# Peeks of 512 keys in two alternating PSUM banks in the attention heads of an eight-core kernel

### What is the reference?

```python
helical = jnp.einsum('bhpsc,bhptc->bhst', qn, kn) / p
dot = jnp.einsum('bshd,bthd->bhst', qh, kh) / math.sqrt(hd)
attn = jax.nn.softmax(alpha * dot + (1.0 - alpha) * helical, axis=-1)
out = jnp.einsum('bhst,bthd->bshd', attn, vh).reshape(b, s, e)
```

### What does the change do?

A peek is one matmul of 512 keys instead of two of 1024 keys in all. There are 16 peeks a head instead of 8. `peek` keeps its two banks, but a peek fills one, `g % 2`, and waits for the reading of the peek two before it. Each step makes two peeks, one behind each half of the scores (two score matmuls). VectorE takes a maximum over 512 for each. Before the first scores, 28 peeks go through six banks (two of `peek`, four of `scores`).

```diff
-        PEEKS = QT * 2
-        PEEK_PLACES = 3
+        PEEK_PARTS = T // BLK
+        PEEKS = QT * PEEK_PARTS
+        PEEK_PLACES = 6
+        PEEKS_OF_STEP = 2
         AHEAD = 3
-        LEAD = 2 * PEEKS - 2
+        LEAD = 2 * PEEKS - 2 * PEEKS_OF_STEP
...
-            return peek[:] if g >= LEAD or g % PEEK_PLACES == 0 else scores[:, g % PEEK_PLACES - 1]
+            if g >= LEAD or g % PEEK_PLACES < 2:
+                return peek[:, g % 2]
+            return scores[:, (g % PEEK_PLACES - 2) // 2, g % 2]
...
-                    before = PEEK_PLACES if g < LEAD else 1
+                    before = PEEK_PLACES if g < LEAD else 2
                     if g >= before:
                         pe.wait_ge(peek_read, g - before + 1)
-                    for j in range(2):
-                        mm = nc.tensor.matmul(place[:, j], q[0:MAX_ROW, slot, 0, tile * P:(tile + 1) * P], k[0:MAX_ROW, slot, 0, tokens(part * 2 + j)],
-                                              start=True, stop=True)
-                    mm.then_inc(peek_ready, 1)
+                    nc.tensor.matmul(place, q[0:MAX_ROW, slot, 0, tile * P:(tile + 1) * P], k[0:MAX_ROW, slot, 0, tokens(part)],
+                                     start=True, stop=True).then_inc(peek_ready, 1)
...
                 for t in range(TOTAL):
                     head, step = divmod(t, STEPS)
-                    if t + AHEAD < TOTAL:
-                        score(t + AHEAD)
-                    if step == TURN_AT and head + 1 < HEADS:
-                        turn_shifts(head + 1)
-                    if t + LEAD < TOTAL_PEEKS:
-                        peek_scores(t + LEAD)
+                    for j in range(2):
+                        if t + AHEAD < TOTAL:
+                            score(t + AHEAD, j)
+                        if step == TURN_AT and j == 0 and head + 1 < HEADS:
+                            turn_shifts(head + 1)
+                        if PEEKS_OF_STEP * t + j + LEAD < TOTAL_PEEKS:
+                            peek_scores(PEEKS_OF_STEP * t + j + LEAD)
                     if t % PAIR == PAIR - 1:
                         weigh(t // PAIR)
...
-                    nc.vector.tensor_reduce(maxima[:, tile, part:part + 1], flat(peek_place(g)), AX.X, ALU.max).then_inc(peek_read, 1)
+                    nc.vector.tensor_reduce(maxima[:, tile, part:part + 1], peek_place(g), AX.X, ALU.max).then_inc(peek_read, 1)
...
                 for t in range(TOTAL):
                     head, step = divmod(t, STEPS)
-                    if t + LEAD < TOTAL_PEEKS:
-                        read_peek(t + LEAD)
-                        if (t + LEAD) % PEEKS == PEEKS - 1:
-                            shifts((t + LEAD) // PEEKS)
+                    for g in range(PEEKS_OF_STEP * t + LEAD, PEEKS_OF_STEP * (t + 1) + LEAD):
+                        if g < TOTAL_PEEKS:
+                            read_peek(g)
+                            if g % PEEKS == PEEKS - 1:
+                                shifts(g // PEEKS)
```

More of the change, by code:

```diff
@@ L1185, in head_attention @@
         probs = s.sb("probs", [P, PROBS, 2, OWN])
-        maxima = s.sb("maxima", [P, QT, 2])
+        maxima = s.sb("maxima", [P, QT, PEEK_PARTS])
         tile_max = s.sb("tile_max", [P, QT])
@@ L1261, in peek_scores @@
                     slot = head % SLOTS
-                    tile, part = divmod(number, 2)
+                    tile, part = divmod(number, PEEK_PARTS)
                     if number == 0:
@@ L1280, in turn_shifts, with score @@
                     nc.tensor.transpose(out[0:QT, head % 2, 0:P], tile_max[:], c["identity"][:]).then_inc(shift_turned, 1)
-                def score(t):
+                def score(t, j):
                     head, step = divmod(t, STEPS)
                     slot = head % SLOTS
-                    if step == 0:
+                    if step == 0 and j == 0:
                         pe.wait_ge(shift_stored, (head + 1) * 16)
-                    if t >= 2:
+                    if t >= 2 and j == 0:
                         pe.wait_ge(probs_ready, t - 1)
[L1290 to L1295, removed]
+                    tile = step * 2 + j
+                    for number, rows in ((1, P), (0, MAX_ROW + 1)):
+                        mm = nc.tensor.matmul(scores[:, t % 2, j], k[0:rows, slot, number, tile * P:(tile + 1) * P], q[0:rows, slot, number],
+                                              start=number == 1, stop=number == 0)
+                    if j == 1:
+                        mm.then_inc(scores_ready, 1)
                 def v_columns(head, tile):
@@ L1319, in _ @@
                 for t in range(AHEAD):
-                    score(t)
+                    for j in range(2):
+                        score(t, j)
                 for t in range(TOTAL):
                     head, step = divmod(t, STEPS)
-                    if t + AHEAD < TOTAL:
-                        score(t + AHEAD)
-                    if step == TURN_AT and head + 1 < HEADS:
-                        turn_shifts(head + 1)
-                    if t + LEAD < TOTAL_PEEKS:
-                        peek_scores(t + LEAD)
+                    for j in range(2):
+                        if t + AHEAD < TOTAL:
[4 more added lines that the diff above has]
+                            peek_scores(PEEKS_OF_STEP * t + j + LEAD)
                     if t % PAIR == PAIR - 1:
@@ L1349, in _ @@
                 copy_out(HEADS - 1)
-            def flat(tile):
-                return tile.rearrange("p j n -> p (j n)")
             @block.vector
```

### Where does the old version spend its time?

How to read it: one execution, slowest core, us unless ns; L and a number is a source line. 1 busy time by engine, 2 the same in 40 slices (tenths; PEclk the granted TensorE clock), 3 DMA queues, 4 the chain that set the end, 5 groups by cost and what they waited for, 6 DMA issues and landing times. The chain is left out here.

```text
span 1355.4 us, 31735 instructions; the slowest of 8 cores (1338.6 to 1355.4 us)
## 1 busy us (share of the span) xinstructions
PE 998.9 (74%) x13868; PEld 499.9 (37%) x13868; DVE 652.0 (48%) x1104; ACT 570.4 (42%) x825; POOL 242.6 (18%) x227
## 2 busy tenths in 40 slices
PE   5789923338778777777677888999278898889546
PEld 2333312237667676764232233442022222222111
DVE  4435972344134251113644533969765555555223
ACT  4466764322323212114446634447325454554322
POOL 0000520323222121110001121727400000000002
PEclk9789965555555555556987999999669999999877
DMA  4014004540321202030101001000143333330120
GB/s 130 2 33 156 0 10 83 86 81 21 54 56 34 43 4 50 5 81 2 62 5 35 0 0 47 13 1 0 38 106 92 89 89 80 89 86 28 53 73 16
DMA packets 106722, 65.50 MB, mean 48 GB/s; under 512 B 75552, under 2 KB 91440, under 8 KB 105904
## 3 DMA queue, kind: packets, MB, share of 16 engines
q1 hardware_dynamic: 106064, 63.36, 19.6%
q0 software_dynamic: 512, 0.02, 0.0%
HBM read 29.89 MB, written 13.77 MB: 32 GB/s over the span
## 5 line engine op out<-in xcount | busy, mean ns | idle before, releaser
L1362 DVE TENSOR_REDUCE att_heads_maxima<-att_heads_peek 128x1 f32<-128x1024 f32 x119 | 145.7, 1224 | 114.5 <-PE att_heads_peek L1271 114.5
L1346 ACT ACTIVATE att_heads_probs<-att_heads_scores 128x1024 f32<-128x1024 f32 x128 | 130.5, 1024 | 156.1 <-PE att_heads_scores L1293 156.1
L1293 PE MATMUL att_heads_scores<-att_heads_q,att_heads_k 128*128 128x512 f16 (+1 forms) x512 | 134.1, 386 | 2.4 <-DVE att_heads_maxima L1362 2.4
L2302 DVE TENSOR_TENSOR delta_scan_state<-delta_scan_work,delta_scan_decays 128x64 f32<-128x64 f32 x127 | 28.5, 224 | 222.2 <-PE delta_scan_work L2054 221.9
L2154 ACT ACTIVATE delta_scan_halves<-delta_scan_work,delta_scan_parity 128x64 f32<-128x64 f32 x128 | 33.3, 311 | 219.9 <-PE delta_scan_work L2067 219.9
L1271 PE MATMUL att_heads_peek<-att_heads_k,att_heads_q 112*128 112x512 f16 x238 | 73.2, 389 | 51.2 <-DVE att_heads_maxima L1362 26.0
L2035 PE MATMUL delta_scan_work<-delta_scan_uw,delta_scan_movers 32*32 32x32 f32 x2048 | 89.3, 240 | 7.2 <-issue 7.2
L2035 PEld LDWEIGHTS delta_scan_work<-delta_scan_uw,delta_scan_movers 32*32 32x32 f32 x2048 | 89.8, 145 | 11.6 <-issue 8.7
L2037 PE MATMUL delta_scan_work<-delta_scan_movers,delta_scan_uw 32*32 32x64 f32 x1024 | 88.6, 298 | 3.9 <-issue 3.9
L2028 PE MATMUL delta_scan_work<-delta_scan_movers,delta_scan_uw 32*32 32x128 f32 x1024 | 75.2, 413 | 17.2 <-ACT delta_scan_halves L2154 9.2
L1293 PEld LDWEIGHTS att_heads_scores<-att_heads_q,att_heads_k 128*128 128x128 f16 (+1 forms) x512 | 45.3, 99 | 103.4 <-issue 50.3
(11 more groups left out here) (292 smaller groups left out, 1931.8 us busy)
## 6 DMA issues: line engine op xcount, KB each, us to landing
att_heads_k<-att_hel_k SPq DMA_DIRECT2D x96, 128.0 KB, 2.4
delta_scan_tables<-delta_tables SPq DMA_DIRECT2D x48, 128.0 KB
ffn_experts<-in_expert SPq DMA_DIRECT2D x2, 2056.0 KB
att_o<-att_heads_out_copy SPq DMA_DIRECT2D x16, 256.0 KB, 2.4
att_heads_q<-att_hel_q SPq DMA_DIRECT2D x96, 32.0 KB, 1.9
att_heads_k<-att_dot_k SPq DMA_DIRECT2D x48, 64.0 KB, 2.3
main_x<-in_x SPq DMA_DIRECT2D x4, 512.0 KB, 10.6
delta_kept_x<-main_x SPq DMA_DIRECT2D x1, 2048.0 KB, 8.0
```

The source lines that it names most:

```text
L1293: mm = nc.tensor.matmul(scores[:, t % 2, j], k[0:rows, slot, number, tile * P:(tile + 1) * P], q[0:rows, slot, number], start=number == 1, ...
L1346: nc.scalar.activation(probs[:, t % PROBS], scores[:, t % 2], ACT.Exp, scale=LOGIT_SCALE).then_inc(probs_ready, 1)
L1362: nc.vector.tensor_reduce(maxima[:, tile, part:part + 1], flat(peek_place(g)), AX.X, ALU.max).then_inc(peek_read, 1)
```

### What were the times without the change?

| | |
|---|---|
| median of 3 runs | 1363.52 us (1362.16 to 1368.01) |
| profiled execution, span of the slowest core | 1355.4 us |
| spans of the cores | 1338.6 to 1355.4 us |
| TensorE matmul, busy over the span | 998.9 us (74%) |
| VectorE | 652.0 us (48%) |
| ScalarE | 570.4 us (42%) |
| L1362, maximum of a peek over 1024 | 119 of them, 145.7 us, 1224 ns each |
| L1346, exponential of a step | 128, 130.5 us, 1024 ns each |
| 1100 to 1140 us, inside the heads | TensorE 35.98, VectorE 23.19, ScalarE 20.33 us of 40, granted clock 1.00 |

### Did it help?

The kernel now needs 2.7% less time.

The changed kernel took 1330.32 us (median of 4 runs, 1322.48 to 1333.77), the kernel before 1365.76 us (median of 4, one of them run again beside the changed kernel). The ratio is 0.9734, 95% interval 0.9693 to 0.9775: faster by 2.7%, which is 35 us between these medians and 33 us against the first three runs of the kernel before (1363.52). In some executions the chip is in a slower state, here in the one run again of the kernel before (1402.86 us): the medians count them, the ratios and the traces do not.

What follows compares the result with a forecast made beforehand. TensorE bounds the head loop, resting only for one wait: 4.33 - 0.62 = 3.71 us a pair. 57 x 0.62 = 35 us, less about 1.5, nets 34 of 1363.5 us: likeliest 1330 us, range 1321 to 1347.

Steps and rivals of the forecast that it cites:

- 57 pairs of steps x 0.62 = 35 us: Head loop: TensorE's 0.62 us wait before each second peek vanishes in the 57 pairs that carry peeks, 35 us.
- 34 us net: Whole kernel: 35 us from the vanished waits, less about 1.5 us for the first 28 peeks, of 1363.5 us.
- The round trip of a bank: Head loop: 0.42 us to the maximum, about 0.69 us for 512 elements, 1.16 us with release; wanted after 1.29 us.
- The floor: Head loop: two steps without the wait take 3.71 us, 2.85 us without peeks plus four peek matmuls of 0.215 us.
- The step that missed: Before the first scores: the first 28 peeks, paced by VectorE alone, get about 1.5 us longer through smaller maxima.
- The rival that the prediction had named: Head loop: maximum's high fixed cost puts round trip over 0.4 us past 1.29; 4.5 us a pair, about 1375; slower 0.04.

### Why was the prediction right?

**The main cause.** In the kernel before, TensorE stood still 0.62 us in every second step, until VectorE had read the only peek buffer; the change hides that reading behind 1.29 us of other matmuls. The prediction named this wait and took 57 pairs of steps x 0.62 = 35 us from it, then gave 1.5 us back for longer maxima at the start, 34 us net. Measured: two steps went from 4.33 to 3.72 us, and the loop from 252.1 to 217.9 us in the mean of the cores, 34.2 us less. With TensorE's order left as before and only the maximum cut from 1024 to 256 keys, the loop took 217.1 us in the mean, and the kernel 1333.9 us, a ratio of 0.973 to the kernel before beside it, the same as the change's 0.973. That shows that the wait alone made the difference.

**The round trip of a bank.** The prediction counted 0.42 us from a peek's start to the maximum, 0.69 us for the maximum, 0.05 us to release it, 1.16 us in all against 1.29 us until the bank is wanted. The trace has 0.42, 0.692 and, with all peeks forced into one bank, 1.17 us from peek to peek; in the change the weight load that waits for the bank goes 0.15 us ahead of its matmul, so the slack is about what was counted (0.13). The prediction took the maximum's length from a multiplication of the same size that reads PSUM (0.688 us), and it held. The Trainium skill, "VectorE: DVE Perf Modes", section "The TRN2 errata — SBUF-src ops pay a fixed extra latency per instruction", gives (N + 151) / 0.96 ns for an fp32 addition of N elements. Carried over to the maximum, which is an estimate, it makes 424, 691 and 1224 ns for 256, 512 and 1024 elements; the traces agree with 425, 692 and 1225 ns.

**The floor.** The prediction put the pace of two steps without the wait at 3.71 us, from the stretch without peeks plus four matmuls. It was 3.72. On the slowest core of each trace the granted clock was 1.00 (2.4 GHz) from 1020 to 1260 us before and from 1040 to 1240 us after; only the first 5 to 6 us of the loop stood at 0.50 (1.2 GHz), in both. So the gain is not the clock's.

**The step that missed.** The prediction had the first 28 peeks, before any scores, paced by VectorE alone and 1.5 us longer through smaller maxima, without a working for the 1.5. The stretch took 19.6 to 19.9 us as before. VectorE does not pace its first part: after the peeks of the first head TensorE waits for a load of the second head's keys, before on core 0, then after on core 2:

```profile
994.29 1.03 PE L1271 MATMUL att_heads_scores<-att_heads_k,att_heads_q 112*128 112x512 f16 x2 [4.19 <-DMA att_heads_k<-att_dot_k]
```

```profile
1001.42 0.61 PE L1274 MATMUL att_heads_scores<-att_heads_k,att_heads_q 112*128 112x512 f16 x1 [4.51 <-DMA att_heads_k<-att_dot_k]
```

In both traces this matmul starts 11.67 us after the first peek, over 1.3 us after VectorE has read the first head's last peek, so a longer first part is hidden. In the second part (8.19 us before, 8.16 us after) VectorE does set the pace, but queued maxima overlap: four in a row last 2.47 us, so they start 0.59 us apart, two of them 1.19 us for 1024 keys against 1.13 us in one. That is 0.06 us for each 1024 keys, 0.4 us over the last six, and VectorE begins 0.42 us earlier since it waits for one matmul instead of two. The two cancel.

So it is in part luck that the net 34 us met the measured 34.2 us of the loop so closely: the gain of the loop was put 1 us too high, and the 1.5 us taken off it did not occur.

**What the prediction left out.** The shift row's DMA must land before the next head's scores, and the steps between are now shorter. On core 0 its landing took 1.5 us in the median and 2.1 at most before, 2.0 and 3.2 after; on core 5 it stayed at 1.6 to 1.7 in the median. On cores 0 and 2 the weight loads of the scores waited for it 3.8 us in all on each, and their loops took 218.9 and 219.5 us; on the other six, with 0.4 to 1.8 us of such waits, the loops took 217.3 to 217.7 us. So the cost is 1 to 2 us on those two cores, by this comparison. The kernel before has 0.7 us of this wait, on one core. The kernel with the short maximum, at the same pace as the change, has 0.8 to 1.2 us of it on seven cores, the kernel with one bank, with 5.27 us for two steps, none. Why the landing itself took longer on some cores was not tried.

**Both halves of the change count.** Two banks, but both peeks directly behind each other, gave a ratio of 0.984 and 3.96 us for two steps: the second maximum queues behind the first and its bank comes free 0.24 us late. Small peeks behind half the scores, but one bank, gave 1.038 and 1421 us. The rival that the prediction had named, a round trip over 1.29 us by 0.4 us or more in each step, did not occur: the round trip of 1.17 us stays under it. With one bank the same 1.17 us stands against 0.65 us of other matmuls, and there a loss of that kind did occur.

### What carries over to other kernels?

When a producer waits for the reader of its single buffer, compare the reader's round trip (hand-over, reading, release) with the work that the producer has until it needs the buffer again; if it is longer, cut the piece in half and use the same space as two buffers, with no more space and a little more work for the reader (VectorE 11 us more here). Halving without the second buffer made it worse here, since the fixed parts are paid more often, and two buffers filled together queue at the reader, so spread the pieces evenly over the producer's work. To test such a theory cheaply, shorten the reader alone and see whether the time falls to the floor. The Trainium skill, "PSUM — Partial Sum Buffer", section "Summary: rules for kernel authors", says to let TensorE write to another bank than the one being read and to guard by bank; in this case the guard by bank is what makes the halves independent, and the runs with one and with two banks (ratios to before of 1.038 and 0.973) show what it is worth.

### What did the runs show of the hardware?

- The maximum over N fp32 elements in PSUM took 425, 692 and 1225 ns for 256, 512 and 1024 elements, but queued ones of 512 start 0.59 us apart and of 1024 1.13 us apart, so 0.1 us of either length overlaps with the next.
- A weight load's wait for a bank that ended 0.15 us before the matmul's turn cost nothing: in the changed kernel, from 1020 to 1220 us, 98 weight loads waited for the maxima up to 0.2 us each, 18.4 us in all, and no matmul was late for it.
